# Setting up a dense deformable convolution, and making its first band, inside the convolution ahead of it

**Trace summary.** One profiled execution on the slowest core, in us unless ns is written; L12 is line 12 of the kernel. 1 busy time (PEld: TensorE's weight loads), 2 busy tenths in 40 slices (PEclk: granted clock), 3 DMA queues, 4 the chain that ended last, 5 costly groups with the idle time before them and its releaser, 6 DMA issues. The chain is left out here.

```text
span 3045.4 us, 98677 instructions
## 1 busy us (share of the span) xinstructions
PE 2440.8 (80%) x44813; PEld 1585.4 (52%) x44813; DVE 1772.7 (58%) x2823; ACT 1530.6 (50%) x1757; POOL 1027.5 (34%) x740
## 2 busy tenths in 40 slices
PE   1774993739999748799999927699994759999998
PEld 0673442527777524355555515477773434555555
DVE  5894656335555464466767661455555535776764
ACT  1222554235555544476666642355555435666665
POOL 0331000035555200555555300455551015545552
PEclk7897996869999869699999968799997778999999
DMA  1577712011111212121221130111113121112221
GB/s 40 161 204 135 110 28 111 3 39 31 30 29 32 84 58 60 50 66 66 68 68 63 51 119 21 31 27 30 30 24 132 26 57 53 66 66 66 69 68 41
DMA packets 219786, 191.40 MB, mean 63 GB/s; under 512 B 77036, under 2 KB 170784, under 8 KB 218784
## 3 DMA queue, kind: packets, MB, share of 16 engines
q1 hardware_dynamic: 219360, 185.02, 22.0%
HBM read 119.96 MB, written 65.01 MB: 61 GB/s over the span
## 5 line engine op out<-in xcount | busy, mean ns | idle before, releaser
L2179 PE MATMUL dense_spread<-dense_cp,kept_spread_yx 32*128 32x512 f32 x2432 | 478.0, 665 | 77.1 <-DVE dense_cp L2338 63.9
L1460 ACT ACTIVATE snake_samp<-snake_s 128x1024 f32<-128x1024 f32 x320 | 321.1, 1023 | 301.8 <-PE snake_s L1390 301.7
L2358 DVE TENSOR_TENSOR dense_hat<-dense_spread,dense_hat 128x1024 f32<-128x1024 f32 x256 | 301.5, 1219 | 235.4 <-PE dense_spread L2179 235.4
L1523 DVE TENSOR_SCALAR snake_hat<-snake_spread 128x1024 f32<-128x1024 f32 x256 | 301.3, 1218 | 207.7 <-PE snake_spread L1368 207.7
L2283 ACT ACTIVATE dense_hat<-dense_spread 128x1024 f32<-128x1024 f32 x256 | 248.6, 1021 | 324.4 <-PE dense_spread L2179 320.2
L1390 PE MATMUL snake_s<-snake_hat,snake_xt 64*64 64x128 f32 x10240 | 338.7, 275 | 19.0 <-ACT snake_samp L1460 18.8
L2229 PEld LDWEIGHTS dense_s<-dense_hat,dense_xt 64*64 64x64 f32 x11264 | 267.4, 133 | 145.2 <-ACT dense_samp L2303 94.3
L2303 ACT ACTIVATE dense_samp<-dense_s 128x864 f32<-128x864 f32 (+1 forms) x384 | 299.3, 834 | 66.2 <-PE dense_s L2229 66.1
L1390 PEld LDWEIGHTS snake_s<-snake_hat,snake_xt 64*64 64x64 f32 x10240 | 286.4, 134 | 85.2 <-issue 42.1
L2229 PE MATMUL dense_s<-dense_hat,dense_xt 64*64 64x108 f32 x11264 | 308.4, 257 | 0.5
L2241 PE MATMUL dense_s<-dense_samp,kept_w_dcn 64*64 64x264 f32 x4608 | 285.0, 388 | 3.6 <-ACT dense_samp L2303 3.6
(11 more groups left out here) (325 smaller groups left out, 3572.0 us busy)
## 6 DMA issues: line engine op xcount, KB each, us to landing
dense_cp<-offs SPq DMA_DIRECT2D x576, 56.0 KB
x<-blur_x SPq DMA_DIRECT2D x16, 1024.0 KB, 5.1
pre<-snake_ob SPq DMA_DIRECT2D x32, 512.0 KB, 4.1
out<-dense_xr SPq DMA_DIRECT2D x64, 256.0 KB, 3.1
gateconv_low<-x SPq DMA_DIRECT2D x24, 512.0 KB, 9.5
dense_cp<-offs SPq DMA_DIRECT2D x256, 48.0 KB
offs<-dcnoff_cm SPq DMA_DIRECT2D x64, 144.0 KB
residual0Silu_x<-x SPq DMA_DIRECT2D x16, 512.0 KB, 9.0
```

Of the source, the lines that this page charges most:

```text
L1460: act.activation(samp[u % 2][:, :, i * MS:(i + 1) * MS, :, :].rearrange("p b m t h -> p b (m t h)"), sample_at(u, i)[:, :, :], ACT.Copy).t ...
L1523: ins = dve.tensor_scalar(strided(hat[u % 2][:, 0:1], GUARD + (4 * tau + 2 * half) * SW * SR, [[8, 2], [SW * SR, 2], [SR, SW], [1, 8]]), s ...
L2179: return pe.matmul(bank[:, :], k.spread_yx[r, kind, :], cp[u % 2][r, tile, :], start=True, stop=True)
L2358: dve.tensor_tensor(h, p_hat[pair][:, :, :].rearrange("p t (r x) -> p (t r) x", x=W), h, ALU.mult).then_inc(main_ready, 1)
```

**Starting point.**

- median of 3 runs: 3042.99 us (3042.19 to 3044.84)
- the profiled execution: 3047.33 us, span 3045.4 us
- TensorE busy: 2440.8 us (80%)
- VectorE busy: 1772.7 us (58%)
- ScalarE busy: 1530.6 us (50%)
- GpSimd busy: 1027.5 us (34%)
- mean granted TensorE clock: 0.898 of full

**Reference program.**

```python
offsets = conv2d(x, offset_w, offset_b)            # 18 channels
mod = sigmoid(conv2d(x, mod_w, mod_b))             # 9 channels, used as their mean
sy, sx = base_y + offsets[:, :9], base_x + offsets[:, 9:]
sampled = bilinear(x, sy, sx)                      # 9 taps, zero outside the image
out = einsum('bckp,ock->bop', sampled, weight)
out = out * mod.mean(axis=1) + bias                # and x + out is returned
```

**Patch.** All float32 tiles of both stages now lie in one allocated block of memory (`Arena`), and all eight PSUM banks in one tensor. `dcn_offsets` is handed a `Dense` object, which owns the tiles and semaphores of the dense stage. Its own buffers overlay tiles of that stage which are not in use yet: `cm` the samples, `sig` the hats of odd bands, `mm` the output tiles. Within `dcn_offsets` GpSimd clears the dense buffers and stages the patches of bands 0 and 1, the DMA queue loads bands 0 and 1 after the stores of unit 2, VectorE turns band 0's patches after unit 1 and clips after units 5 and 6, and behind the last mean and the limit test all engines make band 0's hats. `run` then holds what is left of the dense stage. The gather's stages take their tiles from the same block.

```diff
 class Space:
 
 
-    def __init__(self, nc, ctx, tag):
-        self.nc, self.ctx, self.tag = nc, ctx, tag
+    def __init__(self, nc, ctx, tag, arena=None):
+        self.nc, self.ctx, self.tag, self.arena = nc, ctx, tag, arena
         self.sems = []
         ctx.callback(self.close)
+        if arena is not None:
+            arena.reset()
 
     def sb(self, name, shape, dt=F32):
+        if self.arena is not None and dt == F32:
+            return self.arena.take(shape)
         return self.ctx.enter_context(self.nc.sbuf_tensor(f"{self.tag}_{name}", shape, dt))
 
     def ps(self, name, shape=(P, BANK), dt=F32):
+        if self.arena is not None:
+            return self.arena.take_banks(shape)
         return self.ctx.enter_context(self.nc.psum_tensor(f"{self.tag}_{name}", list(shape), dt))
 
...
+class Arena:
+
+
+    def __init__(self, s, words):
+        self.words, self.size = s.sb("arena", [P, words]), words
+        self.banks = s.ps("banks", (P, 8, BANK))
+        self.reset()
+
+    def reset(self):
+        self.at, self.bank = 0, 0
+
+    def take(self, shape):
+        n = math.prod(shape[1:])
+        self.at += n
+        assert self.at <= self.size
+        return fold(self.words[0:shape[0], self.at - n:self.at], shape)
+
+    def take_banks(self, shape):
+        n = math.prod(shape[1:])
+        used = -(-n // BANK)
+        self.bank += used
+        assert self.bank <= 8
+        flat = self.banks[0:shape[0], self.bank - used:self.bank, :].rearrange("p b x -> p (b x)")
+        return fold(flat[:, 0:n], shape)
 
 
...
-    def __init__(self, s, xn, w, banks, units, taps, row_of, row_step):
+    def __init__(self, s, xn, w, banks, units, taps, row_of, row_step, acc=None):
         self.xn, self.w, self.units, self.taps, self.row_of, self.row_step = xn, w, units, taps, row_of, row_step
-        self.acc = [s.ps(f"acc{i}") for i in range(banks)]
+        self.acc = acc or [s.ps(f"acc{i}") for i in range(banks)]
         self.conv_done = s.sem("conv_done")
 
...
-def dcn_offsets(nc, k, xn, offs, g):
+def dcn_offsets(nc, k, xn, offs, g, d):
 
 
     UI = BANK // W
@@ -1850,15 +1889,13 @@
     RU = 4 * UI
     with ExitStack() as ctx:
         s = Space(nc, ctx, f"dcnoff{g}")
-        conv = TileConv(s, xn, k.w_off3, 6, NU, 9, lambda u, q: RU * u + q, 4)
-        cm = [s.sb(f"cm{i}", [P, GI, UI, W]) for i in range(2)]
-        sig = [s.sb(f"sig{i}", [P, GI, UI, W]) for i in range(2)]
-        mm = [s.sb(f"mm{i}", [P, UI, W]) for i in range(2)]
-        pos = s.sb("pos", [P, PC])
-        far = s.sb("far", [P, GI * NU])
+        conv = TileConv(s, xn, k.w_off3, 6, NU, 9, lambda u, q: RU * u + q, 4, [d.arena.banks[:, i, :] for i in range(6)])
+        cm, sig, mm = d.cm, d.sig, d.mm
+        pos = d.pos
+        far = d.far
         far1 = s.sb("far1", [P, 1])
         far0 = s.sb("far0", [1, 1])
-        p_mean = [s.ps(f"mean{i}") for i in range(2)]
+        p_mean = [d.arena.banks[:, 6 + i, :] for i in range(2)]
         columns_drawn = s.sem("columns_drawn")
         pos_ready = s.sem("pos_ready")
         cm_ready = s.sem("cm_ready")
@@ -1895,6 +1932,7 @@
             pe.wait_ge(far_ready, 1)
             pe.wait_ge(mean_kept, NU - 1)
             pe.matmul(p_mean[NU % 2][0:1, 0:P], far1[:, :], k.ident, start=True, stop=True).then_inc(far_turned, 1)
+            d.spread_first(pe)
 
         @block.scalar
         def _(act):
@@ -1917,18 +1955,26 @@
                                    bias=k.bias3).then_inc(sig_ready, 1)
                 if u >= 1:
                     keep_mean(u - 1)
+                if u == 2:
+                    d.keep_odd(act, 0)
             keep_mean(NU - 1)
+            d.keep_first(act)
 
         @block.gpsimd
         def _(pool):
             pool.iota(pos[:, :], pattern=[[0, NPAT], [1, PW]], base=0, channel_multiplier=0,
                       allow_small_or_imprecise_dtypes=True).then_inc(columns_drawn, 1)
+            d.clear(pool)
+            d.stage(pool, 0)
+            d.stage(pool, 1)
+            d.keep_even(pool, 0)
 
         @block.vector
         def _(dve):
             dve.wait_ge(columns_drawn, 1)
             dve.tensor_scalar(pos[:, :], pos[:, :], k.is_x[:, :], k.place3[:, :], ALU.mult, ALU.add).then_inc(pos_ready, 1)
             dve.wait_ge(pos_ready, 1)
+            d.set_ones(dve)
             for u in range(NU):
                 for b in range(GI):
                     n = GI * u + b
@@ -1937,6 +1983,14 @@
                     dve.tensor_reduce(far[:, n:n + 1], x, AX.XY, ALU.max, apply_absolute_value=True).then_inc(far_seen, 1)
                     dve.wait_ge(far_seen, n + 1)
                     dve.tensor_tensor(x, x, pos[:, 0:W].unsqueeze(1).to_broadcast((P, UI, W)), ALU.add).then_inc(placed, 1)
+                if u == 1:
+                    d.turn_patches(dve, 0)
+                if u == 5:
+                    d.clip_y(dve, 0)
+                    d.clip_x(dve, 0)
+                if u == 6:
+                    d.clip_y(dve, 1)
+                    d.clip_x(dve, 1)
             dve.tensor_reduce(far1[:, :], far[:, :], AX.X, ALU.max).then_inc(chain, 1)
             dve.wait_ge(chain, 1)
             dve.tensor_tensor(far1[:, :], far1[:, :], k.is_offset[:, :], ALU.mult).then_inc(far_ready, 1)
@@ -1944,6 +1998,9 @@
             dve.tensor_reduce(far0[:, :], p_mean[NU % 2][0:1, 0:P], AX.X, ALU.max).then_inc(chain, 1)
             dve.wait_ge(chain, 2)
             dve.tensor_scalar(k.dense[:, :], far0[:, :], 1.0, None, ALU.is_le)
+            d.products(dve, 0, 0)
+            d.products(dve, 0, 1)
+            d.product_last(dve, 0)
 
         @block.sync
         def _(sp):
@@ -1959,13 +2016,17 @@
                     sp.dma_start(offs[0:MOD, :, u * RU + q:(u + 1) * RU:4, :], cm[u % 2][32 * q:32 * q + MOD, :, :, :]).then_inc(stored[u % 2], 16)
                 if u >= 1:
                     store_mean(u - 1)
+                if u == 2:
+                    sp.wait_ge(stored[0], 64)
+                    sp.wait_ge(mod_stored[0], 64)
+                    d.load_first(sp)
             store_mean(NU - 1)
             for slot in range(2):
                 sp.wait_ge(stored[slot], 64 * (NU // 2))
                 sp.wait_ge(mod_stored[slot], 64 * (NU // 2))
 
 
...
+class Dense:
+
+
+    def __init__(self, nc, ctx, k, xn, offs, out, g):
+        self.nc, self.k, self.xn, self.offs, self.g = nc, k, xn, offs, g
+        self.out_v = out.rearrange("(g b) c h w -> g (b c) h w", g=NG)[g]
         s = Space(nc, ctx, f"dense{g}")
...
+        self.arena = a = Arena(s, 28780)
+        self.cp = [a.take([P, 4, 4 * W]) for i in range(2)]
+        self.hat = [a.take([P, K2, 4, PC]) for i in range(2)]
+        self.sig = fold(self.hat[1].rearrange("p t r x -> p (t r x)")[:, 0:8 * BANK], [P, 2, GI, BANK // W, W])
+        self.mod = [a.take([P, 4, PC]) for i in range(2)]
+        self.rows = a.take([P, 2, 4, HP + 4])
+        self.step = a.take([P, NPAT, 8, 8])
+        self.xt = [a.take([P, NP2, 2, C]) for i in range(2)]
+        self.samp = a.take([P, 2, K2, 2, PC])
+        self.cm = fold(self.samp.rearrange("p b t r x -> p (b t r x)")[:, 0:8 * BANK], [P, 2, GI, BANK // W, W])
+        self.sig, self.cm = ([v[:, i, :, :, :] for i in range(2)] for v in (self.sig, self.cm))
+        self.xr = [a.take([P, 4, W]) for i in range(2)]
+        self.mm = self.xr
+        self.pos = a.take([P, PC])
+        self.far = a.take([P, GI * 8])
+        self.p_hat = [a.banks[:, 2 * i:2 * i + 2, :] for i in range(2)]
+        self.p_s = [a.banks[:, 4 + 2 * i:6 + 2 * i, :] for i in range(2)]
...
+    def clear(self, pool):
+        for i in range(2):
+            ins = pool.memset(self.cp[i][:, :, :], 0.0)
+        ins.then_inc(self.cleared, 1)
+        pool.memset(self.rows[:, :, :, HP:HP + 4], 0.0)
+        pool.memset(self.hat[0][:, :, :, W:PC], 0.0)
+        for i in range(2):
+            ins = pool.memset(self.mod[i][:, :, W:PC], 0.0)
+        ins.then_inc(self.cleared, 1)
+
+    def set_ones(self, dve):
+        dve.wait_ge(self.cleared, 1)
+        for i in range(2):
+            ins = dve.tensor_scalar(self.cp[i][:, :, :], self.cp[i][:, :, :], self.k.row_last[:, :], None, ALU.add)
+        ins.then_inc(self.ones_set, 1)
+        dve.wait_ge(self.ones_set, 1)
+
+    def load_first(self, sp):
+        sp.wait_ge(self.ones_set, 1)
+        self.load(sp, 0)
+        self.load(sp, 1)
+
+    def spread_first(self, pe):
+        self.spread_y(pe, 0, 0)
+        self.spread_x(pe, 0, 0)
+        self.spread_y(pe, 0, 1)
+        self.spread_x(pe, 0, 1)
+        self.spread_last(pe, 0)
+
+    def keep_first(self, act):
+        act.wait_ge(self.cleared, 2)
+        self.keep_y(act, 0, 0)
+        self.keep_y(act, 0, 1)
+        self.keep_last(act, 0)
+
+    def run(self):
+
+
+        with ExitStack() as ctx:
+            block = ctx.enter_context(self.nc.Block())
+
+            @block.sync
+            def _(sp):
+                for u in range(NB4):
```

(79 more changed lines are left out.)

563 lines of the change are left out of this document (245 added, 318 removed).

**Outcome.** New time over old: 0.9884, so faster.

| | before | after |
|---|---|---|
| median | 3043.91 us (3042.19 to 3045.36, 4 runs) | 3008.4 us (3004.39 to 3010.58, 4 runs) |
| the profiled execution | 3047.33 us, span 3045.4 us | 3010.58 us, span 3008.7 us |

The ratio is 0.9884, with a 95% interval of 0.9869 to 0.9899: faster by 35.5 us, where 50 us were forecast. The time lies 1.4 us outside the range that was given.

The account below looks back on a forecast made before the run. The prediction took the offset convolution as bound by TensorE, the handover not. 30 us earlier less about 5 us of stall gave net 25 us a group, 50 us for two: 2993 us, 2980 to 3007 in 8 of 10 cases.

Parts of the forecast that it names:

- The handover: From the limit test's last product to band 1's first spread, 48.7 us before: that spread was to start 30 us earlier.
- the hat chain: Band 0's spreads, copies and products left behind the limit test: taken as 15.5 us, where it took 16.8 us before.
- Barrier and branch: Between band 0's hats and band 1's first spread: an estimated 2.5 us for barrier, branch and start.
- The convolution: Offset convolution with the early loads: TensorE was to stall about 5 us a group through unit 3's late store.
- The delay: In the DMA queue: the 30 loads behind unit 2 were to delay unit 3's store by about 16 us.
- The lateness of ScalarE's buffer: At unit 5 of the convolution: ScalarE was to need the buffer some 8 us before it is free.
- The six PSUM banks: In the convolution: they were to absorb part of ScalarE's wait, leaving TensorE a stall of about 5 us.
- the bands after the handover: Later bands of the dense stage: unchanged but for a microsecond or so while band 2's load catches up.
- The other side: Rival: loads and added VectorE and POOL work stall the convolution over 30 us a group, near 3055 us; slower 0.02.
- The queue's slack of 3.8 us a unit: DMA queue in the convolution: 6.9 us of stores issued per unit, then free 3.8 us; said to speak against the rival.

**Why the prediction was right in its direction and its gain 14.5 us too large.**

The change gains because some 49 us lay in each group between the end of the offset convolution and the first spread of the second band. TensorE was busy in only about 15 of them; the rest was setup, loads and the steps of a chain of hats, which need not wait for the last stores and the barrier. It gains 35.5 us and not 59 because the 30 early loads, put into one DMA queue in one block, keep a store from leaving in time, and TensorE stands still inside the convolution: the convolution took 109.3 and 108.6 us where it had taken 97.6 and 98.1. The forecast was a gain of 50 us, 25 a group: 30 in the handover, less 5 in the convolution.

**The handover: right.** I forecast 30 us less a group, by a first spread of band 1 that comes about 18 us after the limit test. The traces have 49.3 and 48.7 us before, 19.4 and 19.2 us after: 29.9 and 29.5 us less. Undone part by part, each part's share of the wait before band 0's hats shows: 30.7 and 29.7 us with everything put back behind the barrier, 24.2 and 24.0 us with the clearing and the patches early, 11.2 and 11.0 us with the loads and clips early too, 0.6 us with the hats early as well. In time these steps were 3045.7, 3033.7, 3026.3 and 3008.4 us. Within this term, the hat chain was taken as 15.5 us, less than the 16.8 us that it had taken before, and no reason was given. From its first spread to the end of VectorE's last product it took 16.8 us again (2475.15 to 2491.94 us), and ScalarE's last copy ended 0.4 us later. Barrier and branch were an estimate of 2.5 us and took 1.5. The two misses have opposite signs, which was luck; what is left of them is under 1 us.

**The convolution: the step that failed.** I said that late stores would make TensorE stall about 5 us a group. The convolution grew by 11.7 us in the first group and 10.5 in the second; 10.1 and 9.9 us of it lie in the one unit with the standstill, the rest in parts that vary between kernels without early loads too (the first 512 products, all before any load, took 26.2 us instead of 25.1 in the first group, and the step to the limit test 0.5 us more in both). The mechanism was the one named: the loads delay unit 3's store, whose buffer ScalarE needs for unit 5. The delay was right too, forecast as 16 us and measured as 16.3. Three things behind it were mis-sized or missing. The lateness of ScalarE's buffer was taken as about 8 us, as if 8 of the 16 were to spare; it was 13.1 us, so that only about 3 were. The buffer is free when the store has landed, and ScalarE went on 3.4 us after the store's issue had ended (2442.12 to 2445.56 us). The six PSUM banks took up 5.9 us of that, and TensorE's standstill was 6.9 and 7.1 us, not 5. And the clock was left out: it was granted at 1.00 before the standstill, had fallen to 0.50 within it, and stayed there for the first 4 us behind it. The 176 recorded products from there to the next mean took 8.62 and 8.20 us, where at full clock 288 take 9.8 us, so 176 take 6.0.

That the block in the queue is the cause is shown: with the same loads issued six at a time, nothing else changed, the convolution took 98.6 and 100.0 us and the kernel 2991.4 us. With the block cut in two, band 0's loads behind unit 2 and band 1's behind unit 5, and band 1's clips behind the limit test, TensorE didn't stand still either (97.6 us in both groups; 2993.0 us). That the work put on VectorE, ScalarE and GpSimd costs the convolution nothing that can be measured is shown by the same run. With only clearing and patches early it took 97.4 and 99.2 us, and the 99.2 had their excess in the first 512 products (26.1 us), which took 24.8 us in the first group with the same work beside them. The fall of the clock is seen in the trace, but no run took it away: with filler products put into the standstill the clock fell all the same. So the standstill and the slow 4 us behind it went only together, with the block.

**The exit: a term that was missing.** The semaphores of the dense stage now live outside the branch and are cleared behind the join of the two branches. Between the groups that makes the gap 6.9 us instead of 3.2. With the clearing put back within the branches the gap was 3.3 us, and the kernel 3006.0 us; that is 2.4 us less, with ranges that overlap, so it is the gap in the trace that shows the cost. I took the bands after the handover as unchanged and didn't ask what else had moved with the object that owns them. What fills the longer gap stays open.

The sum: 59.3 us gained in the handovers, 22.2 lost in the convolutions, 3.7 at the exit leave 33.4; the first group's convolution began 1.7 us earlier and the two dense stages were 1.7 us shorter, which I leave unexplained: 36.8 us, against 36.7 between the two profiled spans. Runs of the changed kernel differ among themselves by 6 us.

**The other side.** The strongest way to be slower was a convolution that stalls over 30 us a group, through buffers that block unit after unit, near 3055 us; that time takes a loss of some 36 us a group, which was not worked out. The queue's slack of 3.8 us a unit was to speak against it. One unit stalled and the next ones did not, as forecast; whether the slack did it or the 10 us by which the later units themselves came later was not separated.

With the loads six at a time, band 1's clips behind the limit test and the semaphores cleared in the branches the kernel takes 2983.2 us, 60 us less than before, with the convolution at 97.4 us again and the handover at 18.5 and 18.3.

**What to carry to other kernels.**

Work moved into a stage whose engines are half idle is free only if the queue that carries it is too: write down what the DMA queue issues in a unit and what slack is left (here 6.9 us and 3.8 us), and how long the buffer behind each store can be late before the busiest engine stands (here some 9 us: 3 to spare at ScalarE, 6 in the banks). Pieces of six loads, 3.8 us, made the stores at most 3 us late and never ScalarE's next unit; a block of 15 loads, 9.7 us, made the store 6.2 us late and was still borne; one of 30, 19.7 us, made it 16.3 us late and was not. A standstill of the busiest engine costs more than its length when the clock falls with it. When an object's life is widened over a branch, look at what is now done behind the join.

**What the runs showed of the hardware.**

Issuing is what these loads cost, not moving data. The 30 loads held the queue 19.7 us (2418.34 to 2438.0), 0.65 us each, while the DMA engines were busy for a quarter of the time (0.24 from 2418 to 2438 us). The Trainium skill, "DMA: Bandwidth & Descriptors", section "Issuing engines are not separate DMA queues", says that starting DMAs on several engines "will only save the time on the sequencer it takes to initiate the DMA, which is usually small relative to the DMA itself". No run here issued them from a second engine; here the queue's time was the cost: 17 us of the kernel's time came back when nothing but the place of the same loads among the queue's issues was changed.

Twenty-four filler products put on TensorE for the standstill of 7 us, with 2 us of idleness left, did not hold the clock: it was granted at 1.00 while they ran and fell to 0.50 behind them, as without them. The filler bought nothing (3007.4 against 3008.4 us, with ranges that overlap); why the clock fell all the same stays open.

GpSimd's staging inside the convolution lengthened one operation of VectorE next to it, an addition of 0.69 us (timeline of the changed kernel, VectorE and GpSimd):

```profile
2402.39 2.82 DVE L1985 TENSOR_TENSOR dense_arena<-dense_arena 128x512 f32<-128x512 f32 x1
```

```profile
2402.37 2.29 POOL L2192 TENSOR_TENSOR dense_arena<-dense_arena 128x1232 f32<-128x1232 f32 x1
```

The Trainium skill, "SBUF — State Buffer", section "Who interferes with whom", has an exclusive port pair for which a VectorE instruction with two SBUF inputs and a GpSimd instruction that reads SBUF contend; the trace agrees, the addition ends 0.55 us after GpSimd's operation does. A second addition did the same beside a multiplication of GpSimd that began at 2412.01 us: it took 1.83 us and ended 0.56 us after it. No longer convolution came of it: with clearing and patches early and no loads it took 97.4 us in the first group, as with all of it behind the barrier.
